# Top-k graph attention and mixture of experts on one core: batches 0 and 1 treated one behind the other, the two similarity weights folded into one, the second threshold search counted by VectorE alone

## What was changed

The weights of the two projections are multiplied once (Wq^T Wk, scaled), so that a batch has one projection (`left`) in place of two, and its similarity is taken against the context itself. The sigmoid becomes a tanh and a scaled copy with gamma in it, and the identity in the symmetrising sum is the plain one. The first group's threshold is picked in two halves, batch 0 and then batch 1, with the residual of batch 0 inside the second half; the moments of batch 1 of `x` go from ScalarE to VectorE. In the second search VectorE counts all eight tiles, and some GpSimd products of the shared expert wait for given probes of it. The orders of all engines' steps are redone. The diff, cut to its core (indentation shortened):

```diff
+    OWN = (NT, Q)
     assert DC == P and DK == D // P and T % CAP == 0 and HALVES == 2 and NT == 4 and D == N == 512 and B == 2 * GROUP
...
     load_context(1)
     load_batch(0)
+    load_batch(1)
     load_w13(sp, Ws1T, Ws3T, None, 0)
     load_w2(sp, Ws2T, None, 0)
-    load_batch(1)
     load_context(2)
     load_context(3)
...
+    def weights_turned():
+        pe.wait_ge(consts_ready, 1)
+        pe.wait_ge(wq_loaded, 16)
+        pe.wait_ge(wk_loaded, 16)
+        dst, done = take(("turned",))
+        nc.tensor.transpose(dst[:, 0:DC], wqkT_sb[:, 0, :], ident[:, :])
+        nc.tensor.transpose(dst[:, DC:2 * DC], wqkT_sb[:, 1, :], ident[:, :]).then_inc(done, 1)
+    def fold():
+        dst, done = take(("fold",))
+        nc.tensor.matmul(dst[:, 0:DC], wq_sb, wk_sb, start=True, stop=True).then_inc(done, 1)
+    def left(b):
         pe.wait_ge(ctx_loaded[b], 16)
         if b == 0:
-            pe.wait_ge(wq_loaded, 16)
-        dst, done = take(("q", b))
-        nc.tensor.matmul(dst[:, :], wq_sb[:, :], ctx_sb[:, b % 2, :], start=True, stop=True).then_inc(done, 1)
-        if b == 0:
-            pe.wait_ge(wk_loaded, 16)
-        dst, done = take(("k", b))
-        nc.tensor.matmul(dst[:, :], wk_sb[:, :], ctx_sb[:, b % 2, :], start=True, stop=True).then_inc(done, 1)
-        pe.wait_ge(qk_ready, 2 * (b + 1))
+            pe.wait_ge(fold_ready, 1)
+        dst, done = take(("left", b))
+        nc.tensor.matmul(dst[:, :], wq_sb, ctx_sb[:, b % 2, :], start=True, stop=True).then_inc(done, 1)
+    def similarity(b):
+        pe.wait_ge(left_ready, b + 1)
         for j in range(NT):
             dst, done = take(("sim", b, j))
-            nc.tensor.matmul(dst[:, :], q_sb[:, j * P:(j + 1) * P], k_sb[:, :],
+            nc.tensor.matmul(dst[:, :], left_sb[:, b % 2, j * P:(j + 1) * P], ctx_sb[:, b % 2, :],
                              start=True, stop=True).then_inc(done, 1)
...
-        for i in tiles:
+        for i in range(NT):
             dst, done = take(("adjT", b, i))
-            nc.tensor.matmul(dst[:, :], ident_g[:, :], adj[b % 2][:, i, :], start=True, stop=False)
+            nc.tensor.matmul(dst[:, :], ident[:, :], adj[b % 2][:, i, :], start=True, stop=False)
             for j in range(NT):
                 last = nc.tensor.matmul(dst[:, j * P:(j + 1) * P], adj[b % 2][:, j, i * P:(i + 1) * P],
-                                        ident_g[:, :], start=False, stop=j == NT - 1)
+                                        ident[:, :], start=False, stop=j == NT - 1, is_transpose=True)
             last.then_inc(done, 1)
...
+            if isinstance(n, int) and 0 < n < SHARED:
+                pe.wait_ge(u_ready, MI * (n - 1) + m + 1)
             rows = slice(m * P, m * P + rows_of(m))
...
+    left(2)
+    left(3)
+    similarity(2)
+    similarity(3)
     turn_adjacency(0)
+    batch_rows(0)
+    pe.wait_ge(shared_split, 2)
+    gate_up(0, 0, 1, range(1))
     turn_adjacency(1)
-    batch_rows(0)
+    gate_up(0, 0, 1, range(1, MI))
     gate(0)
-    pe.wait_ge(shared_split, 2)
-    gate_up(0, 0, 1)
-    turn_logits(0)
     pe.wait_ge(shared_split, 3)
     down(0, 1)
     gate_up(1, 1, 1, range(1))
+    turn_logits(0)
     batch_rows(1, (0, 1))
     gate_up(1, 1, 1, range(1, MI))
     batch_rows(1, (2, 3))
     down(1, 1)
-    gate_up(2, 0, 1, range(1))
+    gate_up(2, 0, 1)
     gate(1)
-    gate_up(2, 0, 1, range(1, 2))
+    gate_up(3, 1, 1, range(1))
     turn_logits(1)
-    gate_up(2, 0, 1, range(2, MI))
+    gate_up(3, 1, 1, range(1, 2))
     down(2, 1)
     turn_adjacency(2)
     turn_adjacency(3)
-    batch_rows(2)
-    gate_up(3, 1, 1)
-    batch_rows(3)
+    gate_up(3, 1, 1, range(2, MI))
+    batch_rows(2, (0, 1))
+    down(3, 1)
+    batch_rows(2, (2, 3))
+    gate_up(4, 2, 1, range(1))
+    batch_rows(3, (0, 1))
     gate(2)
+    batch_rows(3, (2, 3))
+    turn_logits(2)
+    gate_up(4, 2, 1, range(1, 2))
     gate(3)
-    turn_logits(2)
+    places(0)
+    gate_up(4, 2, 1, range(2, MI))
     turn_logits(3)
-    down(3, 1)
-    places(0)
-    gate_up(4, 2, 1)
+    gate_up(5, 3, 1, range(1))
+    down(4, 1)
...
     down(6, 1)
-    gate_up(7, 1, 1)
+    gate_up(7, 1, 1, range(1, MI))
+    expert_rows(SHARED, 0, 1)
     down(7, 1)
...
+    def weights_kept():
+        src, free = given(("turned",))
+        nc.scalar.activation(wqk_sb[:, :, :], src[:, 0:2 * DC].rearrange("p (w c) -> p w c", w=2), ACT.Copy)
+        free_after(free)
+    def fold_kept():
+        src, free = given(("fold",))
+        nc.scalar.activation(wq_sb, src[:, 0:DC], ACT.Copy, scale=SIM_SCALE).then_inc(fold_ready, 1)
+        free_after(free)
+    def left_kept(b):
+        src, free = given(("left", b))
+        if b >= GROUP:
+            act.wait_ge(sim_ready, NT * (b - 1))
+        nc.scalar.activation(left_sb[:, b % 2, :], src[:, :], ACT.Copy).then_inc(left_ready, 1)
+        free_after(free)
...
-        nc.scalar.activation(adj[b % 2][:, :, :], sim[b][:, :, :], ACT.Sigmoid).then_inc(sig_ready, 1)
+        nc.scalar.activation(adj[b % 2][:, :, :], sim[b][:, :, :], ACT.Tanh, scale=0.5).then_inc(tanh_done, 1)
+        act.wait_ge(tanh_done, b + 1)
+        nc.scalar.activation(adj[b % 2][:, :, :], adj[b % 2][:, :, :], ACT.Identity, scale=gamma_c[:, 3:4],
+                             bias=gamma_c[:, 3:4]).then_inc(sig_ready, 1)
...
         act.wait_ge(probe_ready, SEARCH_STEPS * g + k + 1)
-        for j in range(NT):
-            last = nc.scalar.activation(signs[:, j % 2, :], sim[GROUP * g + 1][:, j, :], ACT.Sign, scale=-1.0,
-                                        bias=probe[:, 0, NT + j:NT + j + 1],
-                                        accum_out=probe[:, 1, NT + j:NT + j + 1])
-            if j % 2:
+        for q in range(OWN[g], Q):
+            last = nc.scalar.activation(signs[:, q % 2, :], sim[GROUP * g + q // NT][:, q % NT, :], ACT.Sign,
+                                        scale=-1.0, bias=probe[:, 0, q:q + 1], accum_out=probe[:, 1, q:q + 1])
+            if q % 2:
                 chained(last)
...
+    left_kept(1)
+    similarity_kept(0)
+    similarity_kept(1)
     count(0, 0)
-    row_sums(0, 0, range(0, 2))
     count(0, 1)
-    row_sums(0, 0, range(2, NT))
-    count(0, 2)
-    row_sums(0, 1, range(0, 2))
-    count(0, 3)
-    row_sums(0, 1, range(2, NT))
-    sigmoids(0)
-    sigmoids(1)
     act.wait_ge(pads_ready, 1)
     weight_high(0, 1, 1, shared_hi_ready)
-    row_sums(1, 0)
-    row_sums(1, 1)
+    count(0, 2)
     weight_high(1, 1, 1, shared_hi_ready)
+    count(0, 3)
     weight_high(2, 1, 1, shared_hi_ready)
-    attention(2)
-    attention(3)
-    row_sums(2, 0)
-    row_sums(2, 1)
-    row_sums(3, 0)
-    row_sums(3, 1)
-    sigmoids(2)
+    sigmoids(0)
+    row_sums(0, 0)
+    row_sums(0, 1)
+    left_kept(2)
+    left_kept(3)
+    similarity_kept(2)
+    similarity_kept(3)
+    sigmoids(1)
     normed(0)
     batch_rows_high(0, range(NT))
-    normed(1)
-    sigmoids(3)
-    count(1, 0)
-    logits_turned(0)
     hidden_values(0, 0)
-    count(1, 1)
-    logits_kept(0)
     hidden_values(0, 1)
     hidden_high(0, 0)
     hidden_values(0, 2)
     hidden_high(0, 1)
+    normed(1)
     hidden_high(0, 2)
-    count(1, 2)
+    logits_turned(0)
+    hidden_values(1, 0)
+    batch_rows_high(1, (0, 1))
     result(0)
-    hidden_values(1, 0)
-    count(1, 3)
-    batch_rows_high(1, (0, 1))
+    logits_kept(0)
     hidden_values(1, 1)
     hidden_high(1, 0)
     hidden_values(1, 2)
     hidden_high(1, 1)
+    hidden_high(1, 2)
     batch_rows_high(1, (2, 3))
-    hidden_high(1, 2)
+    sigmoids(2)
+    row_sums(2, 0)
+    row_sums(2, 1)
+    hidden_values(2, 0)
...
+    def x_rows(b):
+        dve.wait_ge(x_loaded[b], 16)
+        for j in range(NT):
+            last = nc.vector.bn_stats(bn[:, j, :], x_sb[b][:, j, :])
+        aggregate(last, mv_x, bn, x_moments)
+    def sample(g, tiles):
+        for q in tiles:
             b, j = GROUP * g + q // NT, q % NT
             dve.wait_ge(sim_ready, NT * b + j + 1)
             last = nc.vector.bn_stats(bn_s[:, q, :], sim[b][:, j, 0:SAMPLE])
+        return last
...
+    def search(g, k, fill=None):
+        for q in range(OWN[g]):
+            unread = above[:, q, :] if q < NT else below[q % 2].bitcast(BF16)[:, q // 6 * N:q // 6 * N + N]
+            last = nc.vector.tensor_scalar(unread, tile_of(g, q), probe[:, 0, q:q + 1], None,
                                            ALU.is_ge, ALU.add, accum_out=probe[:, 1, q:q + 1])
-        chained(last)
-        mine = probe[:, 1, 0:NT]
+        counted = mark(last)
+        if fill is not None:
+            fill()
+        after(counted)
+        mine = probe[:, 1, 0:OWN[g]]
         chained(nc.vector.tensor_scalar(mine, mine, -2.0, float(N), ALU.mult, ALU.add))
-        dve.wait_ge(signs_ready, SEARCH_STEPS * g + k + 1)
+        if OWN[g] < Q:
+            dve.wait_ge(signs_ready, SEARCH_STEPS * g + k + 1)
         if k == 0:
```

(230 more changed lines are left out.)

200 lines of the change are left out of this document (96 added, 104 removed).

## What the kernel has to compute

```python
def xattn(h, adj_raw, Wq, Wk, gamma_raw):             # h: context, adj_raw: layernorm(x)
    Q, K = (h @ Wq.T), (h @ Wk.T)                      # split into 4 heads, d = 32
    sim = einsum('bhnd,bhmd->bnm', Q, K) / (sqrt(d) * H)
    threshold = top_k(sim, int(n * 0.3))[0][:, :, -1:]
    A = sigmoid(sim) * (sim >= threshold)
    A = (A + swapaxes(A, -1, -2)) * 0.5
    return (1 - sigmoid(gamma_raw)) * adj_raw + sigmoid(gamma_raw) * A
def ffn(x, ...):
    scores = sqrt(softplus(x @ gate_w.T)); idx = top_k(scores + gate_b, 2)
    # place each row in a slot of its expert (CAP = 256), y = W2(silu(W1 x) * W3 x), weighted
    return y + (silu(x @ Ws1.T) * (x @ Ws3.T)) @ Ws2.T  # the shared expert
x = x + xattn(ctx_512, layernorm(x), Wq, Wk, gamma_raw)
x = x + ffn(layernorm(x), ...)
```

## Baseline

| | before |
|---|---|
| median of three runs | 488.36 us (486.54 to 488.42) |
| profiled execution | 487.77 us, span 485.7 us |
| TensorE busy | 413.8 us, 85% |
| VectorE busy | 288.3 us, 59% |
| ScalarE busy | 275.9 us, 57% |
| GpSimd busy | 193.8 us, 40% |

### Profiler output for the unedited kernel

One profiled execution on the slowest core, in us unless ns is written; L12 is line 12 of the kernel. 1 busy time (PEld: TensorE's weight loads), 2 busy tenths in 40 slices (PEclk: granted clock), 3 DMA queues, 4 the chain that ended last, 5 costly groups with the idle time before them and its releaser, 6 DMA issues.

```text
span 485.7 us, 7934 instructions
## 1 busy us (share of the span) xinstructions
PE 413.8 (85%) x2792; PEld 360.8 (74%) x2792; DVE 288.3 (59%) x649; ACT 275.9 (57%) x515; POOL 193.8 (40%) x170
## 2 busy tenths in 40 slices
PE   6500399869889889999988999999999999999991
PEld 2100146669677687999888999999999999999991
DVE  1489678576985742993404556566565656566620
ACT  4499769886332464523326565656666656565631
POOL 2100219332331220424372455556665555555322
PEclk9965599889988899999999999999999999999996
DMA  7800023913202620332474788898888888898433
GB/s 238 299 1 0 1 86 120 363 44 45 43 3 44 241 107 1 45 45 32 131 190 109 191 252 248 260 254 211 239 208 229 241 239 251 250 258 243 70 45 43
DMA packets 28811, 71.88 MB, mean 148 GB/s; under 512 B 3344, under 2 KB 3600, under 8 KB 28784
## 3 DMA queue, kind: packets, MB, share of 16 engines
q1 hardware_dynamic: 19440, 50.58, 30.9%
q0 software_dynamic: 9344, 20.98, 23.1%
HBM read 50.57 MB, written 20.97 MB: 147 GB/s over the span
## 4 chain that ended last, share of the span: by engine, by line
PE 73%; ACT 14%; DVE 4%; POOL 3%; issue 3%; DMA 0%; POOLq 0%; ACTq 0%; DVEq 0%; SPq 0%
PE gu_bank L447 13%; PE gu_bank L448 13%; PE gu_bank L449 13%; PE y_bank L447 7%; PE y_bank L449 6%; PE y_bank L448 6%; ACT signs L715 4%; PE bank_t L436 4%; ACT signs L726 4%; PE bank_t L418 4%; PE bank_t L428 2%; PE bank_t L430 1%; PE bank_t L502 1%; ACT xn L657 1%; ACT adj L666 1%
## 5 line engine op out<-in xcount | busy, mean ns | idle before, releaser
L447 PE MATMUL gu_bank<-xT_hi,w_hi 128*128 128x256 f32 (+1 forms) x576 | 163.1, 283 | 1.7 <-DVE xT_lo L1286 1.7
L448 PE MATMUL gu_bank<-xT_lo,w_hi 128*128 128x256 f32 (+1 forms) x576 | 162.7, 282 | 0.0
L449 PE MATMUL gu_bank<-xT_hi,w_lo 128*128 128x256 f32 (+1 forms) x576 | 161.9, 281 | 0.0
L1300 DVE TENSOR_TENSOR w_lo<-w_raw,w_hi 128x1408 fp32r<-128x1408 f32 (+1 forms) x48 | 79.8, 1665 | 49.4 <-ACT w_hi L697 49.4
L447 PEld LDWEIGHTS gu_bank<-xT_hi,w_hi 128*128 128x128 f32 (+1 forms) x576 | 104.2, 181 | 2.9 <-DVE xT_lo L1286 1.9
L1514 POOL DMA_INDIRECT out<-y_sb,slot_token x32 | 68.5, 2142 | 91.6 <-ACT y_sb L920 86.7
L448 PEld LDWEIGHTS gu_bank<-xT_lo,w_hi 128*128 128x128 f32 (+1 forms) x576 | 103.9, 180 | 0.8
L449 PEld LDWEIGHTS gu_bank<-xT_hi,w_lo 128*128 128x128 f32 (+1 forms) x576 | 104.4, 181 | 0.0
L674 ACT ACTIVATE silu_g<-gu_bank 128x256 f32<-128x256 f32 (+1 forms) x72 | 27.6, 383 | 78.5 <-PE gu_bank L449 78.3
L697 ACT ACTIVATE w_hi<-w_raw 128x1408 fp32r<-128x1408 f32 (+1 forms) x51 | 71.7, 1407 | 0.1
L447 PE MATMUL y_bank<-w_hi,hidden_hi 128*128 128x512 f32 (+1 forms) x144 | 60.2, 418 | 7.7 <-POOL hidden_lo L1475 7.7
(11 more groups left out here) (174 smaller groups left out, 621.3 us busy)
## 6 DMA issues: line engine op xcount, KB each, us to landing
w_raw<-in_W1T SPq DMA_DIRECT2D x16, 704.0 KB, 5.4
w_raw<-in_W3T SPq DMA_DIRECT2D x16, 704.0 KB, 6.2
w_raw<-in_W2T SPq DMA_DIRECT2D x16, 512.0 KB, 4.8
x_sb<-in_x SPq DMA_DIRECT2D x4, 1024.0 KB, 7.6
out<-x_sb SPq DMA_DIRECT2D x4, 1024.0 KB, 5.6
xn_rows<-xn SPq DMA_DIRECT2D x4, 1024.0 KB, 5.6
out<-y_sb POOLq DMA_DIRECT2D x8, 512.0 KB, 5.8
w_raw<-in_W2T SPq DMA_DIRECT2D x16, 192.0 KB, 5.4
```

The lines of the kernel that those rows point to most:

```text
L447: nc.tensor.matmul(dst, w[0], v[0], start=first, stop=False)
L448: nc.tensor.matmul(dst, w[0], v[1], start=False, stop=False)
L449: return nc.tensor.matmul(dst, w[1], v[0], start=False, stop=last)
L1300: nc.vector.tensor_tensor(lo[:, :, :], raw[:, :, :], hi[:, :, :].bitcast(F32), ALU.subtract).then_inc(w_split, 1)
```

## Timing with the edit

Run time went down by 4.3%.

| | before | after |
|---|---|---|
| median of four runs | 487.67 us (486.54 to 488.42) | 466.71 us (465.46 to 467.67) |
| ratio | 1 | 0.957 (0.953 to 0.961) |
| span of the profiled execution | 485.7 us | 465.9 us |
| TensorE busy / not busy | 413.8 / 71.9 us | 403.2 / 62.7 us |

The kernel is faster by 21 us, 4.3%. Not busy is the span less the busy time. Of the 19.8 us between the two spans, TensorE does 10.6 us less work and stands idle 9.2 us less.

A forecast was written before the change was run, and what follows sets the result against it. The prediction took TensorE's progress through attention and shared blocks to set the time, held up before by ScalarE's list. 8 + 6 + 2.5 - 3, about 14 us gained, gave 474.5 us, range 465 to 486.

The forecast's parts named there:

- the largest term: TensorE reaching the adjacency of batch 2 near 141 us in place of 149.3: 8 us won.
- Batch 0's first shared block starts about 15 us earlier: On TensorE: batch 0 needs only half a threshold pick, so its first shared block starts about 15 us earlier.
- The second search ends near 121 us, as before, though VectorE counts all eight tiles: On VectorE: search begins near 86 us, not 94.5; 16 more counts, less waits for ScalarE, end it near 121 us.
- The adjacency of batch 2 is there by about 138 us, TensorE gets to it near 141, 8 us won: Adjacency ready by about 138 us; TensorE, partly held by GpSimd products, there near 141 instead of 149.3: 8 us won.
- The other way in which the forecast said that it might fail: VectorE's longer search and extra moments delay batches 2 and 3 by 12 us, TensorE runs dry: about 492 us; slower 0.08.
- Two chunks of a gate_up done ahead of it are worth 6 us: On TensorE before batch 2's adjacency: two of three chunks of the next gate_up, 8.8 us whole, already done: 6 us more.
- The end: 2.5 us: First expert's rows turned ahead of the last down, taking out most of the 2.5 us between 256.9 and 259.4.
- New waits of 3 us while batches 2 and 3 are normed: Set against the gain: 3 us of new waits while batches 2 and 3 are normed with less filler.
- The price of VectorE counting alone, 12 us on a loaded engine: Second search on VectorE: eight tiles in place of four, 16 counts more at 743 ns, some 12 us.

## Looking back

### Why the prediction was right about the direction and too small in size

**The main cause.** TensorE's list sets the end, and by the first expert's first matmul it was ahead by 19.4 us (240.0 us in place of 259.4); the experts then take the same time. In the profiles TensorE has 10.6 us less work (403.2 us busy in place of 413.8) and 9.2 us less idle time. Four parts of the change were undone one at a time in the changed kernel: with the adjacency turned by plain matmuls it was 3.9 us slower, with batches 0 and 1 picked together 4.5, with the second search's counts shared with ScalarE 6.6, and with the old order at the end of the shared stage 6.9. With all four undone it took 493.3 us, 26.6 us more and 6 us more than the kernel before. So these four parts, in orders that fit them, are the gain; the rest of the change, in the orders that it has here, is worth nothing without them. What the folded weights or the tanh give by themselves was not measured.

The forecast was 474.5 us, a gain of 14 us; 466.7 us, a gain of 21, was measured, inside the range. That the time lies in the range owes something to luck: the largest term failed by 5 us, and terms that were too small, of the wrong sign or missing made up for more than that. The terms:

- *Batch 0's first shared block starts about 15 us earlier.* Right in size: its first gate_up matmul moved from 93.2 to 78.4 us. The reason given, that batch 0 needs only half a pick, carries a part of it: with batches 0 and 1 picked together the matmul was at 83.1 us, so picking in halves gave 4.7 of the 14.8 us. The order on TensorE is another part: before, the turns of batch 1 and the gate of batch 0 stood ahead of the block, and now they stand behind its first chunk or behind all of its gate_up; no run takes the rest apart.
- *The second search ends near 121 us, as before, though VectorE counts all eight tiles.* Right: 121.7 us. But it was to begin near 86 us in place of 94.5, and began at 91.4. The 94.5 us were ScalarE's first count; VectorE's first count was at 91.2 us before, so nothing was won at the start. Before, the search took 27.8 us, 9.2 of them VectorE's waits for ScalarE's counts; after, it took 30.3.
- *The adjacency of batch 2 is there by about 138 us, TensorE gets to it near 141, 8 us won.* This step failed. VectorE finished it at 146.4 us, and TensorE, which was free at 143.4, waited 3.1 us for it; 2.7 us were won. The pick from its first operation to the first adjacency tile took 20.1 us before (120.5 to 140.6) and 22.0 after (121.7 to 143.7), where the forecast had put about 14; the trace of the kernel before already showed the 20. Behind the pick stands a branch on a value that VectorE reads, where it was idle 1.4 us before and 3.6 after, 2.9 of them waiting for nothing that the profile shows. The other way in which the forecast said that it might fail, VectorE's chain delaying batches 2 and 3, was thus partly there: VectorE, not TensorE, sets when batch 2 begins. In the kernel before, VectorE's first count of the second search and its first tile of batch 2's adjacency (start us, length, line, operation, idle before it):

```profile
91.22 0.74 DVE L987 TENSOR_SCALAR_CACHE_REDUCE above<-sim,probe 128x512 bf16<-128x512 f32 x1 [0.18 <-DVE bracket L978]
...
140.55 6.84 DVE L1152 SCALAR_TENSOR_TENSOR adj<-sim,thr,adj 128x512 f32<-128x512 f32 x8 [1.35 <-issue]
```

- *Two chunks of a gate_up done ahead of it are worth 6 us.* In the trace they are: a whole gate_up takes 8.8 us, the two chunks are 256 of its 352 rows, about 6.4 us by that share, and they ran before the wait. It was not undone by itself.
- *The end: 2.5 us.* Too small. Only the gap in front of the first expert was counted. GpSimd's list was missed: the last block's products stood behind four gathers that stood behind an add waiting for ScalarE. The new end alone on the kernel before gives 3.6 us, and taking it out of the changed kernel costs 6.9. In the changed kernel one of three chunks of the last gate_up already stands ahead of block 6's down, so TensorE has less work to cover the late products: with the old end it waited 4.2 us for them, and 1.4 in the kernel before.
- *New waits of 3 us while batches 2 and 3 are normed.* Wrong in sign: from batch 2's first tile to the first expert TensorE was idle 9.0 us before (3.1 of them after block 6's down) and 1.2 after. In the trace the rows' turns now stand between pieces of the shared blocks; no run took this apart.
- *Missing from the sum:* the transposing form of the 64 turns. Four turns took 0.89 us as plain fp32 matmuls and 0.43 so at the same granted clock; 16 tiles make 7 us of TensorE work, and 3.9 us of time when it was undone. The Trainium skill's page "TensorE: Matmul & The Clock Gate", section Terms, calls that mode 4 times faster for fp32; against the plain matmuls with an identity here it is 2.1 times, and the measurement decides.
- *The price of VectorE counting alone, 12 us on a loaded engine,* was looked at from VectorE only. Sharing the counts again shortened the search by 2.8 us and made the kernel 6.6 us slower, for ScalarE waits in order for each probe, and a result copy behind the wait held GpSimd's next product 8 us, and ScalarE's own next activation 7 us. This holds for the one placement of the counts that was tried.

### What to carry to other kernels

Price a shared step by what stands behind it in each engine's list, not by its busy time: an engine that must wait for another's probe holds everything after it. An order that sends half a batch group on gains where the other half fills the first engine's wait. When orders are redone together, undo parts one at a time and all together, since what is left can be slower than the start.

### What the runs showed of the hardware

The granted clock after the same short wait was not the same in each run. In the changed kernel TensorE waited 3.1 us up to 146.5 us; from 146.4 to 152.5 us it was granted 0.50, its level of 1.2 GHz, and then 1.00, its level of 2.4 GHz. With the adjacency turned by plain matmuls it waited 3.0 us at the same place and was granted 1.00 from 148.6 to 152.5 us. The first pair of 512-wide matmuls behind the wait took 2.08 us in the changed kernel and 1.12 with plain turns. With the old end of the shared stage the wait there was 3.0 us and with batches 0 and 1 picked together 3.1 us, both with turns in the transposing form, and the next 4 us were granted 0.57.

The form of the turns does not explain this by itself. The slow pair of matmuls ran ahead of the first turn behind the wait. With all four parts undone, plain turns of batch 0 behind a wait of 3.9 us were granted 0.67 from 66.4 to 71.6 us. With the second search's counts shared with ScalarE, transposing turns behind a wait of 2.4 us were granted 1.00. What decides is open.
